# A decoder layer in which rounders, router's weights and low parts are placed anew, and gated products move to ScalarE and GpSimd

### What does this kernel compute?

```python
x = _layernorm(x + attn(x, W_qkv, W_out, b_out))      # 16 heads; q, k, v rounded to fp8 e4m3 with one scale each
x = _layernorm(x + xattn(ctx_512, x, Wq, Wk, gamma))
x = _layernorm(x + ffn(x, ...))                       # 8 experts, top 2, and a shared one

# xattn: h is the context, adj_raw is x
Q = h @ Wq.T; K = h @ Wk.T
sim = Q @ K.T (summed over 4 heads) / (4 * 4)
A_learned = sigmoid(sim) * (sim >= 76th largest of its row)
A_learned = (A_learned + A_learned.T) / 2
out = (1 - sigmoid(gamma)) * adj_raw + sigmoid(gamma) * A_learned

# ffn, for every token
comb = top-2 softmax of x @ gate_w.T;  sgate = sigmoid(x @ se_gate_w.T)
expert_e = (silu(x @ w_gate[e].T) * (x @ w_up[e].T)) @ w_down[e].T
y = sum_e comb[e] * expert_e + sgate * shared expert (256 hidden)
```

### What was edited?

- The context's similarities are made from one product: Wq'Wk is multiplied once, the context goes through it (`context_q`), and the result meets the context itself. One product and one copy for each half of the context go away. The similarities of batch 1 come later.
- Batch 2's rounders of queries and keys come ahead of batch 0's first residual, and GpSimd's sums for the keys come ahead of its two inverse deviations.
- The ten rounds of top-k of batch 1 are spread otherwise: two ahead of the router's scores, none between its scores and its weights, six in the loop of the experts.
- In batches 0 and 1 VectorE's `hidden` is gone: ScalarE copies the upward product from its bank (`upward_out`), and GpSimd multiplies it by the silu (`gate`).
- GpSimd's ten low parts of the weights are made in two stretches (0 to 5 and 6 to 9) instead of three, and batch 2's first gate product waits for the first five only.

```diff
-            def context_qk(hf):
-                for kind in range(2):
-                    src = full(act, ("cq", kind, hf))
-                    release(act.copy(qkcT[:, kind, hf * 512:(hf + 1) * 512], src[:, :]), ("cq", kind, hf))
+            def context_q(hf):
+                src = full(act, ("cq", hf))
+                release(act.copy(qcT[:, hf * 512:(hf + 1) * 512], src[:, :]), ("cq", hf))
...
@@ gpsimd
+            def gate(b, f):
+
+                n = b * NP2 + f
+                read_out(pool, ("g", b, f))
+                read_out(pool, ("u", b, f))
+                pool.tensor_tensor(hid1[:, n % RING, :, :], hid1[:, n % RING, :, :], silu[:, n % 2, :, :],
+                                   ALU.mult).then_inc(gated_done, 1)
...
                 if b == 0:
+                    on_grid(2, 1)
                     inv_std(0, 1)
                     inv_std(1, 1)
-                if b + 2 < B:
+                    pool.wait_ge(x2_done, QT)
+                    on_grid(2, 0)
+                elif b + 2 < B:
...
                 if b == SPLIT:
                     full(pool, ("g", b - 1, NP2 - 1))
                     full(pool, ("u", b - 1, NP2 - 1))
-                    low_weights(0, 2)
                     pool.wait_ge(adj_done, QT * (b + 1))
-                    low_weights(2, 8)
+                    low_weights(0, 6)
...
-                    low_weights(8, NWG)
+                    low_weights(6, NWG)
...
-                for f in range(NP2):
-                    weigh_hidden(b, f)
...
+                if b < SPLIT:
+                    gate(b, 0)
+                    for f in range(NP2):
+                        if f + 1 < NP2:
+                            gate(b, f + 1)
+                        weigh_hidden(b, f)
...
@@ scalar
+            def upward_out(b, f):
+
+                n = b * NP2 + f
+                src = full(act, ("u", b, f))
+                if n >= RING:
+                    act.wait_ge(hid_done, n - RING + 1)
+                release(act.copy(hid1[:, n % RING, :, :], src[:, :].rearrange("p (f s) -> p f s", f=2)), ("u", b, f))
...
                     silus(b, f)
+                    if b < SPLIT:
+                        upward_out(b, f)
...
@@ vector
                     split_maxima(1, 1)
+                    rounders_of_queries_and_keys(2)
                     residual1(0)
                     adjacency_sum(0)
                     residual2(0)
                     norm2(0)
-                    rounders_of_queries_and_keys(2)
-                    topk_rounds(1, 0, 1)
+                    topk_rounds(1, 0, 2)
...
                 found = router_scores(b)
-                if b == 0:
-                    topk_rounds(1, 1, 3)
                 router_weights(b, found)
...
                 if b == 0:
-                    topk_rounds(1, 3, 4)
+                    topk_rounds(1, 2, cuts[2])
...
-                    hidden(b, f)
-                    if b == 0 and f == 0:
-                        topk_rounds(1, 4, cuts[2])
+                    if b >= SPLIT:
+                        hidden(b, f)
...
-                    if second and f + 1 < NP2:
+                    if b == 0:
+                        topk_rounds(1, (3, 4, 6, 7, 8)[f], (4, 6, 7, 8, 9)[f])
+                    elif second and f + 1 < NP2:
                         topk_rounds(b + 1, cuts[2] + f, cuts[2] + f + 1)
...
@@ tensor
-            similarities(1)
             queries_keys(1)
...
             great_transpose(0, amax3[:, 0:2])
+            similarities(1)
             context_across(1)
...
-                    pe.wait_ge(wlow_done, NWG)
+                    pe.wait_ge(wlow_done, NWG // 2 if name == "g" else NWG)
```

More of the change, by code:

```diff
@@ L87, in decoder_layer @@
         iota = sb("iota", [P, NE])
-        wcT = sb("wcT", [P, 2, P])
+        wqk = sb("wqk", [P, P])
         with nc.sbuf_tensor("xT_ctxT_qkcT_wgT_wuT", [P, 5 * TOK], F32) as place_t:
@@ L101, in decoder_layer @@
         ctxT = place_t[:, KC * TOK:(KC + 1) * TOK]
-        qkcT = place_t[:, (KC + 1) * TOK:(KC + 3) * TOK].rearrange("p (k s) -> p k s", k=2)
+        qcT = place_t[:, (KC + 1) * TOK:(KC + 2) * TOK]
         sim = sb("sim", [P, NT, S])
@@ L193, in decoder_layer @@
         plan(("ct", 0), "SA1")
-        plan(("cq", 0, 0), "SA0")
-        plan(("cq", 1, 0), "ST0")
+        plan(("cq", 0), "SA0")
         plan(("sim", 0), "SA1")
@@ L198, in decoder_layer @@
         plan(("ct", 1), "SA1")
-        plan(("cq", 0, 1), "SA0")
-        plan(("cq", 1, 1), "ST0")
+        plan(("cq", 1), "SA0")
         plan(("sim", 2), "ST0")
@@ L307, in decoder_layer @@
         silu_done, hid_done = sem("silu_done"), sem("hid_done")
+        gated_done = sem("gated_product_done")
         yo_done, out_done = sem("yo_done"), [sem(f"out_done{i}") for i in range(2)]
@@ L392, in _ @@
             pool.memset(ident[:], 0.0).then_inc(const_step, 1)
-            pool.memset(wcT[:], 0.0).then_inc(consts, 1)
+            pool.memset(wqk[:], 0.0).then_inc(consts, 1)
             pool.memset(ctxT, 0.0).then_inc(consts, 1)
@@ L469, in weigh_hidden @@
                 n = b * NP2 + f
-                read_out(pool, ("u", b, f))
+                if b < SPLIT:
+                    pool.wait_ge(gated_done, n + 1)
+                else:
+                    read_out(pool, ("u", b, f))
                 weight = cb[:, 2 * f:2 * f + 2, :] if 2 * f < NE else cb[:, NE:NE + 1, :].broadcast_to((P, 2, S))
                 pool.tensor_tensor(hid[:, 2 * f:2 * f + 2, :], hid1[:, n % RING, :, :], weight, ALU.mult).then_inc(hid_done, 1)
+            def gate(b, f):
+                n = b * NP2 + f
+                read_out(pool, ("g", b, f))
+                read_out(pool, ("u", b, f))
+                pool.tensor_tensor(hid1[:, n % RING, :, :], hid1[:, n % RING, :, :], silu[:, n % 2, :, :],
+                                   ALU.mult).then_inc(gated_done, 1)
             on_grid(0, 0)
@@ L518, in _ @@
                     on_grid(b + 2, 2)
-                for f in range(NP2):
-                    weigh_hidden(b, f)
-                    if b + 2 == B and f == 2:
-                        inv_std(0, B)
+                if b < SPLIT:
[4 more added lines that the diff above has]
+                        weigh_hidden(b, f)
+                else:
+                    for f in range(NP2):
+                        weigh_hidden(b, f)
+                        if b + 2 == B and f == 2:
+                            inv_std(0, B)
             for t in range(QT):
@@ L662, in silus @@
                 src = full(act, ("g", b, f))
-                if n >= 2:
+                if n >= SPLIT * NP2 + 2:
                     read_out(act, ("u", (n - 2) // NP2, (n - 2) % NP2))
+                elif n >= 2:
+                    act.wait_ge(gated_done, n - 1)
                 release(act.activation(silu[:, n % 2, :, :], src[:, :].rearrange("p (f s) -> p f s", f=2),
                                        ACT.Silu), ("g", b, f))
+            def upward_out(b, f):
[4 more added lines that the diff above has]
+                release(act.copy(hid1[:, n % RING, :, :], src[:, :].rearrange("p (f s) -> p f s", f=2)), ("u", b, f))
             act.wait_ge(warm_set, 1)
@@ L671, in _ @@
             src = full(act, ("cw",))
-            release(act.copy(wcT[0:D, :, 0:D], src[0:D, 0:2 * D].rearrange("p (k d) -> p k d", k=2)), ("cw",))
+            release(act.copy(wqk[0:D, 0:D], src[0:D, 0:D]), ("cw",))
             context_across(0)
-            context_qk(0)
+            context_q(0)
             x_across(0)
@@ L694, in _ @@
             scale_qkv(1, 1)
-            context_qk(1)
+            context_q(1)
             similarities(2)
@@ L748, in _ @@
                     weights_of_tokens(0)
+                    upward_out(0, 0)
                     attended(1, 1)
@@ L774, in _ @@
                     weights_of_tokens(b)
+                    if b < SPLIT:
+                        upward_out(b, 0)
                 for f in range(1, NP2):
@@ L1084, in _ @@
                 cuts_s = cuts_later if before else cuts_first
-                cuts = (0, 0, 5) if b == 0 else (0, 3, 5) if second else (0, 4, 6)
+                cuts = (0, 0, 3) if b == 0 else (0, 3, 6) if second else (0, 4, 6)
                 if b == 0:
@@ L1112, in _ @@
                         topk_rounds(b + 1, cuts[1] + 1, cuts[2])
-                last_round = cuts[2] + NP2 - 1
+                last_round = 9 if b == 0 else cuts[2] + NP2 - 1
                 if b >= SPLIT:
@@ L1166, in context_across, with context_q @@
                 transposes(("ct", hf), [(lambda d, j=j: d[0:D, j * P:(j + 1) * P], ctx_sb[:, 4 * hf + j, :]) for j in range(4)])
-            def context_qk(hf):
+            def context_q(hf):
                 read_out(pe, ("ct", hf))
-                for kind in range(2):
-                    dst = begin_fill(pe, ("cq", kind, hf))
-                    end_fill(pe.matmul(dst[:, :], wcT[:, kind, :], ctxT[:, hf * 512:(hf + 1) * 512], start=True, stop=True), ("cq", kind, hf))
```

(10 more changed lines are left out.)

### What does the profiler show before the change?

One profiled execution on the slowest core, in us unless ns is written; L12 is line 12 of the kernel. 1 busy time (PEld: TensorE's weight loads), 2 busy tenths in 40 slices (PEclk: granted clock), 3 DMA queues, 4 the chain that ended last, 5 costly groups with the idle time before them and its releaser, 6 DMA issues.

```text
span 238.7 us, 4082 instructions
## 1 busy us (share of the span) xinstructions
PE 217.4 (91%) x1384; PEld 158.2 (66%) x1384; DVE 186.4 (78%) x568; ACT 120.4 (50%) x213; POOL 94.3 (40%) x99
## 2 busy tenths in 40 slices
PE   7999997879989957999899999998998999999991
PEld 2554674736565634768565787776476999889980
DVE  5299689999987898999989589999986778562123
ACT  2444366789896861116876455469654321213100
POOL 8400028649041643333451334359552155122621
PEclk9999999999999999999999999999999999999998
DMA  4799100000000002400001042000000600006001
GB/s 138 239 356 304 56 7 15 23 0 3 0 3 0 1 22 55 173 0 3 1 23 25 3 147 101 0 0 1 3 0 4 220 22 4 0 15 229 3 0 44
DMA packets 12208, 13.39 MB, mean 56 GB/s; under 512 B 2446, under 2 KB 11419, under 8 KB 11675
## 3 DMA queue, kind: packets, MB, share of 16 engines
q1 hardware_dynamic: 12186, 13.13, 17.8%
HBM read 11.18 MB, written 1.09 MB: 51 GB/s over the span
## 4 chain that ended last, share of the span: by engine, by line
PE 45%; DVE 5%; ACT 4%; issue 3%; POOLq 0%; POOL 0%; ACTq 0%; DVEq 0%
PE MU L1324 10%; PE MG L1324 9%; PE MU L1337 4%; PE MG L1337 4%; PE AV L1281 3%; PE SA L1337 3%; PE ST L1266 3%; ACT wgu_expo_silu L637 2%; PE AV L1306 2%; PE SA L1247 2%; PE AV L1161 2%; DVE negm L899 2%; PE SA L1161 1%; PE AV L1357 1%; DVE work L824 0%
## 5 line engine op out<-in xcount | busy, mean ns | idle before, releaser
L637 ACT ACTIVATE wgu_expo_silu<-ST,cexp 128x512 f32<-128x512 f32 x64 | 40.3, 686 | 7.5 <-PE ST L1266 7.4
L472 POOL TENSOR_TENSOR wd_hid<-hid,cb 128x512 f32<-128x512 f32 x20 | 25.6, 1296 | 46.0 <-DMA cb<-comb_dram 26.2
L899 DVE TENSOR_REDUCE negm<-SA 128x2 f32<-128x512 f32 x64 | 41.0, 682 | 2.1 <-PE SA L1247 1.9
L665 ACT ACTIVATE wgu_expo_silu<-MG 128x512 f32<-128x512 f32 x20 | 12.0, 598 | 45.7 <-PE MG L1324 45.7
L419 POOL TENSOR_TENSOR qs<-qs,qm 128x512 f32<-128x512 f32 x11 | 14.0, 1271 | 45.7 <-DVE qm L870 40.6
L449 POOL TENSOR_TENSOR rstd<-vare,halfneg 128x2 f32<-128x2 f32 (+1 forms) x16 | 10.2, 639 | 45.2 <-DVE vare L924 45.2
L1266 PE MATMUL ST<-qx,kmask 128*128 128x256 bf16 x128 | 23.1, 274 | 4.8 <-ACT wgu_expo_silu L637 2.8
L819 DVE MAX8 top<-work 128x8 f32<-128x256 f32 x72 | 26.7, 412 | 0.0
L977 DVE TENSOR_TENSOR hid<-MU,wgu_expo_silu 128x512 f32<-128x512 f32 x20 | 13.8, 689 | 15.8 <-PE MU L1324 13.6
L824 DVE MATCH_REPLACE8 work<-top,work 128x256 f32<-128x256 f32 x64 | 25.7, 408 | 0.0
L1247 PE MATMUL SA<-kmask,qx 128*128 128x512 bf16 x64 | 22.0, 381 | 3.1 <-DMA qx<-zeros 1.6
(11 more groups left out here) (215 smaller groups left out, 483.0 us busy)
## 6 DMA issues: line engine op xcount, KB each, us to landing
cb<-comb_dram SPq DMA_DIRECT2D x4, 1152.0 KB, 5.7
x_sb<-in_x_dram SPq DMA_DIRECT2D x2, 512.0 KB, 5.0
wgu_expo_silu<-in_L_ffn_w_gate_dram SPq DMA_DIRECT2D x1, 1024.0 KB, 8.8
wgu_expo_silu<-in_L_ffn_w_up_dram SPq DMA_DIRECT2D x1, 1024.0 KB, 7.5
wd_hid<-in_L_ffn_w_down_dram SPq DMA_DIRECT2D x2, 512.0 KB, 6.1
out_dram<-yo SPq DMA_DIRECT2D x8, 128.0 KB, 1.7
wqkv_avT_attn<-in_L_attn_W_qkv_dram SPq DMA_DIRECT2D x1, 512.0 KB, 5.1
kmask<-k SPq DMA_DIRECT2D x32, 16.0 KB, 1.8
```

The source lines that it names most:

```text
L472: pool.tensor_tensor(hid[:, 2 * f:2 * f + 2, :], hid1[:, n % RING, :, :], weight, ALU.mult).then_inc(hid_done, 1)
L637: release(act.activation(expo[:, h % ER, :, :], src[:, :].rearrange("p (t s) -> p t s", t=QT), ACT.Exp, scale=cexp[:, 0:1]), ("st", b, h))
L899: release(dve.tensor_reduce(negm[:, t, h:h + 2], src[:, :].rearrange("p (h s) -> p h s", h=2), AX.X, ALU.max, negate=True), ("s", b, i))
```

### How long did it take before?

| | before |
|---|---|
| time, median of 3 (lowest, highest) | 241.43 us (240.47, 241.44) |
| the profiled execution: time, span | 240.49 us, 238.7 us |
| TensorE, VectorE, ScalarE, GpSimd busy | 91%, 78%, 50%, 40% of the span |
| busy from 80 to 100 us: TensorE, VectorE, ScalarE, GpSimd | 15.43, 18.69, 8.79, 8.01 us of 20 |
| the same from 140 to 160 us | 19.87, 19.72, 10.35, 7.50 us of 20 |
| granted TensorE clock | 1.00 in every stretch of 20 us, 0.96 in the last one |

### Did it help?

The edit saved 1.0% of the run time.

| | before | after |
|---|---|---|
| time, median of 5 (lowest, highest) | 241.34 us (240.47, 241.44) | 238.76 us (238.62, 239.30) |
| ratio, 95% interval | | 0.9896 (0.9863 to 0.993) |
| the profiled execution: time, span | 240.49, 238.7 us | 238.88, 237.1 us |
| TensorE, VectorE, ScalarE, GpSimd busy | 91, 78, 50, 40% | 91, 77, 53, 45% |

The change makes the kernel 2.58 us faster.

What follows compares the result with a forecast made beforehand. TensorE was taken to be held up by others in batch 0's part, so gains lie before about 112 us, and to be full in batch 1's. 3.6 + 1.0 - 0.4 = 4.2 us won gives 237.2 us, range 235.0 to 240.2.

Steps and rivals of the forecast that it cites:

- Router and queries: Ahead of batch 0's experts: router's weights 2.0 us earlier, wait for batch 2's queries 1.6 us gone, 3.6 us won.
- Batch 0's experts: Experts' loop of batch 0: no faster, VectorE sets the pace, gated products saved are nearly all spent on top-k rounds.
- ScalarE's last upward copy: Behind batch 0's experts: the copy comes ahead of batch 2's exponentials on ScalarE, 0.4 us lost.
- The start: Start of the kernel: one product and one copy less per context half, a similarity moved back, 1.0 us won.
- The way to the other side: Batch 1: ScalarE's ordered upward copies make ten fills wait 0.6 us each, 6 us lost, 243.8 us; slower overall 0.07.

### Why was the prediction right in its sign, and too high in its gain?

Forecast were 237.2 us in a range of 235.0 to 240.2; measured were 238.76, against 241.34 before. The main cause stands: TensorE had waited 2.65 us for the router's weights and 1.59 us for batch 2's queries, and with both gone it comes from batch 0's projection to batch 2's first query scores in 18.18 us instead of 22.18. With the rounders, GpSimd's sums and the top-k rounds around the router put back as before, that stretch took 22.31 us again and the kernel 239.93 us. But the forecast put at 0.4 us what the experts' loop and the work behind it give back, and that was 3.2 us.

- **Router and queries, 3.6 us forecast, 4.0 measured.** The router's weights follow the transposed tokens after 6.00 us instead of 8.74, and the query scores follow the router's weights after 3.05 us instead of 4.71; GpSimd's earlier sums, whose delay was taken to cost nothing, cost 0.40 us ahead of the tokens. The mechanism is the one that was forecast, but its size was in part luck. VectorE was forecast to have the router's weights ready 2.0 us earlier; counted from the tokens it had them 4.1 us earlier (after 4.55 us instead of 8.68), and TensorE, which then had other work to do, used 2.74 of them. What was left out: in the kernel before, GpSimd's sums for batch 2 also held up two small operations of the router on VectorE. A cast of 128x4 elements took 0.84 us and ended 0.02 us after GpSimd's sum; after the change, with no GpSimd operation under way, it took 0.17, and with the placing put back 0.84 again.
- **Batch 0's experts were forecast to keep their pace, and ran 1.88 us slower** (20.29 us against 18.41). This step failed twice. The forecast counted VectorE's work in the loop, five gated products of 0.69 us less and top-k rounds of 1.45 us more, as nearly even. That sum held: VectorE was busy there for 17.67 us before and 19.33 after, 1.6 of them the hold that follows. But it didn't ask where in the loop the rounds stand: two rounds in the second pair hold back the row maxima that free TensorE's score banks, and TensorE waits 0.76 us and then 0.21. And it took GpSimd's added products as free since GpSimd had time. VectorE's split of the maxima (two operations of 0.18 us) then fell on GpSimd's gated product and weighing and took 1.95 us. With that one gated product held until the split was done, the split took 0.36 us, the loop 18.76 and the kernel 237.28 us. With the second round moved into VectorE's idle time ahead of the loop, both losses went, the loop took 17.44 us and the kernel 236.23. Whether six rounds could have stood in the loop without a wait wasn't run.
- **ScalarE's last upward copy, 0.4 us forecast, 1.34 measured** (4.10 us from the end of the experts to batch 2's first exponentials, instead of 2.76). The copy itself is 0.59 us, but it waits for the end of the last fill. The copy of the maxima and two scalings, which before began ahead of that end (at 109.86 and 110.51 us, with the end at about 111.2), now follow it, and the table load of 1.28 us follows them. With the first three ahead of the copy the stretch took 2.76 us and the kernel 237.32 us.
- **The start (one query product instead of two), 1.0 us forecast**, 0.86 in the traces. The one query product alone, on the kernel before, was 0.8 us ahead in its trace and 1.6 us faster in its median.
- **The way to the other side, 243.8 us because ScalarE's copies in batch 1 would keep TensorE's fills waiting for their banks**, didn't come: from 135 to 160 us TensorE waited for nothing before and for 0.2 us after the change. After is 1.63 us ahead at batch 1's projection and 1.6 us ahead at the end.

The traces' sum is 0.86 + 4.00 - 1.88 - 1.34 = 1.64 us, and the profiled executions differ by 1.61. The medians differ by 2.58. The profiled execution of before is at the low end of its own runs (240.49 us at a mean granted clock of 0.997; of nine runs timed later eight had 0.991 or 0.992 and 240.8 to 242.7 us). There is no trace of one of those, so where their 0.9 us lie stays open, and only 1.64 us of the 2.58 are traced to a place.

What the gated products do is so not one number. As moved, they cost: with them back on VectorE the kernel takes 237.27 us, 1.5 less. With four top-k rounds behind the first query scores, batch 0's experts took 17.44 us with the moved products (the placing put back) and 18.47 us without them (the kernel before with the one query product alone), so there they pay 1.0 us in the loop, and cost 1.34 us behind it through ScalarE's order. Whether they pay with one round in each pair and ScalarE's order mended at once wasn't run.

GpSimd's hold on VectorE is shown by the held product: with it out of the way the cast and the subtraction took 0.18 us each. The Trainium skill, page "SBUF — State Buffer", section "SBUF: two separate sides", says that VectorE in a two-port mode, or with two SBUF inputs against a GpSimd operation that reads SBUF, shares a port pair with GpSimd, and that whichever starts first keeps it for its whole instruction. The trace agrees: GpSimd's operations began first, and the cast and the subtraction ended 0.03 us after them, while the row maxima, read from PSUM, kept their 0.68 us and the replacements of the top-k their 0.41. In which mode the cast, with its one input, ran the trace doesn't show.

### What carries over to other kernels?

Work moved to an idle engine isn't priced by its own duration and that engine's idle time alone: look at what stands behind it in that engine's order (here a copy of 0.59 us delayed exponentials by 1.34) and at the small operations of VectorE that will fall on it when it goes to GpSimd. When work is moved within a loop that another engine waits on, look at each pass and not only at the sum: two rounds in one pass cost TensorE about 1 us though VectorE had no more to do in the loop than before, and the second one cost nothing in idle time ahead of it. And set up milestones that both traces have, and take the differences: what is won early and given back later shows at once, where the busy times show nothing.

### What did the runs show of the hardware that was not expected?

- A VectorE operation of 128x16 elements that takes 0.18 us took 0.73 and 1.22 us beside GpSimd's products of 128x512 and ended with them; with GpSimd's product placed behind it, 0.18 us. In that loop the inverse was not seen: GpSimd's products kept 1.26 to 1.31 us. Later it was: with the change, a low part on GpSimd that began at 175.99 us, while VectorE's subtraction of 128x512 for `x2low` was under way (175.79 to 176.57), took 1.72 us, where their median is 1.27. No run takes that one apart.
- After a wait of 2.64 us, TensorE's next eight products took 3.27 us in the profile of the one query product alone, and 3.28 us behind a wait of 2.65 with the placing put back, but 1.89 us behind the same wait in the profile of the kernel before. The mean granted clocks were 0.993, 0.990 and 0.997; two of the stretches in the first, a window each (its length, TensorE's busy time, granted clock, DMA share, GB/s):

```profile
84.00:86.00 2.00, 0.65 (x13) 1.00 0.10 25
...
88.00:90.00 2.00, 2.00 (x6) 0.50 0.20 49
```

  0.50 is the lower of the two levels, 1.2 GHz, against 2.4. It cost nothing there: in the kernel before the query scores behind it had 1.59 us to wait for their DMA, and with the lower clock they followed the router's weights after 4.72 us as against 4.71. So a trace in which a wait costs little can be one in which the engine ran at full clock behind it, while behind the same wait in another execution it did not. With the wait gone, in the five profiles with the changed placing, the granted clock was 1.00 in every stretch of 10 us up to 230 us.
